# Attention over 16 heads: the projection of the keys in even steps, that of the queries in odd steps

## The reference, cut to the stage that changes

The model embeds 16 images of 288 tokens by 256 features, then runs an attention layer, a latent attention with experts, and a distance attention with experts. The change is in the first attention alone. The softmax runs over the index `i` of the keys.

## Time and profile before

| | before |
|---|---|
| median of three runs | 4593.21 us |
| profiled execution, its own time | 4588.79 us |
| its span | 4587.0 us |
| PE busy in the span | 3619.0 us (79%) |
| DVE busy | 2782.9 us (61%) |
| ACT busy | 2356.8 us (51%) |
| stretch 600 to 1000 us (attention): PE / DVE / ACT busy of 400 | 359.05 / 273.00 / 319.59 us |
| granted PE clock in that stretch | 0.97 |

### The profile page before, as it was taken

The page is one execution under the profiler, slowest core; times in us unless marked ns, Lnnn a source line. Parts: engine busy times, 40 slices in busy tenths (PEclk is TensorE's granted clock), DMA queues, the critical chain, the costliest instruction groups (busy, mean ns, idle before and its releaser), DMA issues. The chain is left out here.

```text
span 4587.0 us, 84237 instructions
## 1 busy us (share of the span) xinstructions
PE 3619.0 (79%) x26274; PEld 3214.4 (70%) x26274; DVE 2782.9 (61%) x6520; ACT 2356.8 (51%) x6032; POOL 973.5 (21%) x1371
## 2 busy tenths in 40 slices
PE   0188888888989978999999960997666129999989
PEld 0188888888888866777777750897444019899989
DVE  8366666666666665666666650665444764566656
ACT  0187877787777764555555530664222003344433
POOL 0011111111121110111111126222554016000034
PEclk9999999999999998999999985998677559999999
DMA  3722222222222220000000002564010011233333
GB/s 84 231 56 51 47 56 50 52 49 51 50 53 50 51 59 1 0 0 0 0 0 0 0 10 77 190 195 133 29 31 21 0 29 51 67 120 117 118 96 93
DMA packets 166607, 271.33 MB, mean 59 GB/s; under 512 B 28451, under 2 KB 101700, under 8 KB 165522
## 3 DMA queue, kind: packets, MB, share of 16 engines
q0 software_dynamic: 77088, 168.92, 14.0%
q1 hardware_dynamic: 74450, 88.04, 6.4%
q10 hardware_dynamic: 15008, 13.65, 0.9%
HBM read 124.04 MB, written 65.80 MB: 41 GB/s over the span
## 5 line engine op out<-in xcount | busy, mean ns | idle before, releaser
L878 POOL DMA_DIRECT2D k_t<-k_of_pair x524 | 268.2, 525 | 1262.5 <-DVE k_of_pair L1058 1213.9
L598 ACT ACTIVATE lat_prob<-lring,lat_neg_max 96x96 f32<-96x96 f32 (+2 forms) x795 | 275.9, 414 | 378.5 <-DVE lat_neg_max L631 378.5
L441 ACT ACTIVATE attn_prob<-ring,attn_neg_max 96x288 f32<-96x288 f32 x777 | 375.6, 490 | 173.2 <-DVE attn_neg_max L471 173.2
L412 PE MATMUL attn_p_t<-ident,attn_prob 96*96 96x96 f32 x2322 | 249.4, 255 | 156.3 <-DVE attn_prob_t L119 146.9
L466 ACT ACTIVATE attn_prob<-attn_prob,attn_inv_sum 96x288 f32<-96x288 f32 x774 | 354.8, 524 | 0.0
L412 PEld LDWEIGHTS attn_p_t<-ident,attn_prob 96*96 96x96 f32 x2322 | 217.7, 131 | 173.8 <-issue 172.9
L631 DVE TENSOR_REDUCE lat_neg_max<-lring 96x1 f32<-96x96 f32 (+2 forms) x795 | 234.9, 346 | 171.1 <-PE lring L554 167.0
L471 DVE TENSOR_REDUCE attn_neg_max<-ring 96x1 f32<-96x288 f32 x777 | 304.8, 443 | 4.4 <-PE ring L402 2.3
L571 PE MATMUL lat_p_o<-lat_prob_t,lv 96*32 96x288 f32 (+2 forms) x1578 | 305.8, 330 | 0.0
L402 PE MATMUL ring<-k_t,q_t 128*96 128x288 f32 x1554 | 272.9, 310 | 3.3 <-DMA k_t<-k_of_pair 2.2
L115 ACT ACTIVATE attn_prob_t<-attn_p_t 96x864 fp32r<-96x864 f32 x257 | 227.7, 886 | 92.2 <-PE attn_p_t L412 90.3
(11 more groups left out here) (420 smaller groups left out, 11543.2 us busy)
## 6 DMA issues: line engine op xcount, KB each, us to landing
k_t<-k_of_pair POOLq DMA_DIRECT2D x524, 144.0 KB, 2.9
ex_raw<-in_L_ffn_ew POOLq DMA_DIRECT2D x48, 512.0 KB, 4.4
xs<-zero_rows ACTq DMA_DIRECT2D x20, 640.0 KB, 8.7
ex_x<-xs SPq DMA_DIRECT2D x32, 384.0 KB, 5.8
ys<-ex_y SPq DMA_DIRECT2D x32, 384.0 KB, 2.6
ex_x<-xs SPq DMA_DIRECT2D x32, 360.0 KB, 5.3
ys<-ex_y SPq DMA_DIRECT2D x32, 360.0 KB, 4.7
sh_x<-rows SPq DMA_DIRECT2D x32, 288.0 KB, 3.8
```

The costliest lines, as they stand in the source:

```text
L412: mm = pe.transpose(self.p_t[:, at:at + TR], self.prob[:, hd % 2, j, TR * kt:TR * kt + TR], ident[0:TR, 0:TR])
L441: act.activation(self.prob[:, hd % 2, j], self.scores(hd, j), ACT.Exp, bias=self.neg_max[:, hd % 2, j:j + 1], accum_out=self.row_sum[:, hd ...
L598: act.activation(self.prob[:, hd % 2, self.row[j]:self.row[j] + TR * (j + 1)], self.place(hd, j), ACT.Exp, bias=self.neg_max[:, hd % 2, j: ...
L878: pool.dma_start(k_t[HD * half:HD * half + HD, m % 2, i], k_of_pair[HD * i:HD * i + HD, m % 2])\
```

```diff
-    qk_at = {hd: (hd + 4) // 2 for hd in steps if hd % 2 == 0}
+    k_at = {hd: (hd + 4) // 2 for hd in steps if hd % 2 == 0}
+    q_at = {hd: (hd + 3) // 2 for hd in steps if hd % 2}
...
-        order += [("q", qk_at[hd]), ("k", qk_at[hd])] if hd in qk_at else []
+        order += [("k", k_at[hd])] if hd in k_at else []
+        order += [("q", q_at[hd])] if hd in q_at else []
         order += [("v", v_at[hd], i) for i in range(2)] if hd in v_at else []
...
-    qk_full, v_full = Tally(sem("qk_full"), 2 * KE), Tally(sem("v_full"), 2 * KV)
+    q_full, k_full, v_full = Tally(sem("q_full"), KE), Tally(sem("k_full"), KE), Tally(sem("v_full"), 2 * KV)
+
+    def all_extra(k_parts, q_parts, v_parts):
+
+        extra = {hd: k_parts(m) for hd, m in k_at.items()} | {hd: q_parts(m) for hd, m in q_at.items()}
+        for hd, g in v_at.items():
+            extra[hd] = join(extra[hd], v_parts(g))
+        return extra
...
-            late = {hd: stack_keys(m) for hd, m in qk_at.items()}
+            late = {hd: stack_keys(m) for hd, m in k_at.items()}
...
-            def qk_parts(m):
+            def q_parts(m):
                 def parts(act, b):
-                    wait(act, qk_full, b, 2 * m + 1)
+                    wait(act, q_full, b, m + 1)
...
-                    wait(act, qk_full, b, 2 * m + 2)
+                return parts
+
+            def k_parts(m):
+                def parts(act, b):
+                    wait(act, k_full, b, m + 1)
...
-            extra = {hd: qk_parts(m) for hd, m in qk_at.items()} | {hd: v_parts(g) for hd, g in v_at.items()}
+            extra = all_extra(k_parts, q_parts, v_parts)
...
+            def project(n, w, full, m):
+                def pair(pe, b):
...
+                    u = at_use(n, m)
+                    ring.claim(pe, b, u)
+                    for k in range(KD):
+                        mm = matmul3(pe, ring.bank(u)[:, 0:S], parts(w, k, slice(128 * (m % KE), 128 * (m % KE) + 128)), parts(x_t, k),
+                                     k == 0, k == KD - 1)
+                    mm.then_inc(full.sem, 1)
+                return pair
+
+            project_k = lambda m: project("k", wk, k_full, m)
+            project_q = lambda m: project("q", wq, q_full, m)
...
-            extra = {hd: project_qk(m) for hd, m in qk_at.items()} | {hd: project_v(g) for hd, g in v_at.items()}
+            extra = all_extra(project_k, project_q, project_v)
```

More of the change, by code:

```diff
@@ L931, in _ @@
             x_parts(at_first)
-            qk_parts(KE)(act, -1)
-            qk_parts(KE + 1)(act, -1)
+            for m in range(KE, KE + 2):
+                k_parts(m)(act, -1)
+                q_parts(m)(act, -1)
             heads.act_exps(act, -1, NH)
             v_parts(KV)(act, -1)
-            extra = {hd: qk_parts(m) for hd, m in qk_at.items()} | {hd: v_parts(g) for hd, g in v_at.items()}
+            extra = all_extra(k_parts, q_parts, v_parts)
             heads.act_steps(act, -1, extra)
@@ L955, in turn_x @@
                     mm.then_inc(turned_x.sem, 1)
-            def project_qk(m):
-                def both(pe, b):
+            def project(n, w, full, m):
+                def pair(pe, b):
                     if m == KE:
                         wait(pe, x_low, b, KD)
[L961 to L968, removed]
+                    u = at_use(n, m)
[7 more added lines that the diff above has]
+            project_q = lambda m: project("q", wq, q_full, m)
             def project_v(g):
@@ L1025, in _ @@
             for m in range(KE, KE + 2):
-                project_qk(m)(pe, -1)
+                project_k(m)(pe, -1)
+                project_q(m)(pe, -1)
                 wait(pe, q_low, -1, m + 1)
@@ L1067, in parts, with k_parts @@
                     ins.then_inc(q_low.sem, 1)
+                return parts
+            def k_parts(m):
+                def parts(dve, b):
                     wait(dve, k_high, b, m + 1)
@@ L1107, in _ @@
             out = lambda m: (o_t[:, m % 4], bv[:, m % KE:m % KE + 1])
-            qk_parts(KE)(dve, -1)
-            qk_parts(KE + 1)(dve, -1)
+            for m in range(KE, KE + 2):
+                k_parts(m)(dve, -1)
+                q_parts(m)(dve, -1)
             heads.dve_first(dve)
             v_parts(KV)(dve, -1)
-            extra = {hd: qk_parts(m) for hd, m in qk_at.items()} | {hd: v_parts(g) for hd, g in v_at.items()}
+            extra = all_extra(k_parts, q_parts, v_parts)
             heads.dve_steps(dve, -1, out, extra)
```

## The result

| | before | after |
|---|---|---|
| median | 4592.76 us of 4 runs | 4441.74 us of 4 runs (4440.83 to 4455.89) |
| ratio | | 0.9675, 95% interval 0.9651 to 0.9699 |
| span of the profiled execution | 4587.0 us | 4438.6 us |
| PE, DVE, ACT busy in 600 to 1500 us | 806.01, 610.31, 716.12 us | 872.00, 681.39, 799.52 us |
| granted PE clock there | 0.96 | 1.00 |

A forecast was written before the change was run, and what follows sets the result against it. TensorE was taken to set the pace, busy 359 of 400 us. 64 waits shortened by 1.6 us give about 105 us, faster products behind them 20 us; forecast 4470 us, range 4420 to 4550.

The forecast's parts named there:

- The main cause: Attention loop, even step: VectorE waits 0.73 us for ScalarE's queries, then spends 1.05 us on their low part before the copy.
- The copy ends earlier: VectorE's low copy of the turn, in the attention loop, was to end 1.4 to 1.8 us earlier.
- The wait falls: TensorE's wait in the odd step without projection: from 2.24 to some 0.6 us, 64 times, about 105 us.
- a few tenths: Other odd step, queries on top of 1.02 us for values: next copy ends about as TensorE arrives, small loss possible.
- TensorE's moved products: About 0.8 us of TensorE's work moves from ahead of the waiting turn's step into the idle stretch; its sum stays the same.
- The clock: Turn and output products run longer right behind the idle stretch; some comes back, about 0.3 us each or 20 us.
- The way to a slower kernel: Queries plus values delay the next even step's turn 1.4 us, 1.2 us stay at the old place: about 4616 us; slower 0.07.

The follow-up runs named there:

- the run with half of the change: Against the kernel before, only the queries made in steps with hd % 4 == 0 move one step later, into the step with the wait; 4439.46 us, ratio 0.9662.

## Why the prediction was right

**The main cause.** Once in four steps TensorE's turn waited 2.24 us for VectorE to copy the turn before it out of PSUM. VectorE came to that copy late because, in the even step ahead, its list held the queries' low part: 0.73 us of waiting for ScalarE's high part and 1.05 us of work. The change puts that behind the copy. With the move made for these queries alone, the kernel took 4439.46 us, the whole gain (the full change: 4441.74 us, before: 4592.76 us); with the move made for the other queries alone it took 4612.13 us, and the wait was still there, 90.8 us in 39 times.

**The copy ends earlier, at the lower end of the forecast.** The prediction said 1.4 to 1.8 us. From the even step's turn to the start of the copy it was 3.76 us before and is 2.37 us after, 1.39 us less. It is not the full 1.8 us, in part because VectorE still waits for ScalarE there, 0.22 us for the keys.

**The wait falls, by a little more than forecast.** The prediction had the turn's wait fall from 2.24 to some 0.6 us, 105 us in all. TensorE's idle time per four steps fell from 2.41 to 0.64 us, 113 us in all. The turn that used to wait does so only once in 16 steps now, for 0.97 us, where VectorE also normalizes the next image. The rest is waits of 0.34 to 0.46 us at the turn of the next even step, behind the step with queries and values: the prediction had allowed for a few tenths there.

**TensorE's moved products are the lesser part.** The prediction named two things, VectorE's shorter list and 0.8 us of products moved into the stretch. With the move made for the queries that stood ahead of the wait, but their products left in the even step and only the evictions moved, the kernel took 4474.76 us: 118 of 153 us. At most 35 us depend on where the products stand, and some of that was a bank of the ring that this variant holds longer (9.8 us of waits in 900 us).

**The clock was the term that was mis-sized.** The prediction gave 20 us for turn and output products that run slowly right behind the idle stretch. It is twice that: TensorE's busy time for the same products fell by 0.62 us per four steps, 40 us. Behind one wait the granted clock was 0.50 in the turn and 0.75 in the output products, and it is 1.00 in both after the change. This was so behind half of the waits (20 falls of the clock at 39 waits in 900 us); there twelve output products took 3.60 to 4.29 us, behind the other waits 2.76 us where no product of the bias stands between them, as after the change. That the idle stretch is the cause, and not the banks or the transfers, was shown by filling it with products of no use in the kernel before: 4543.59 us, 49 us less, with the wait as long as it was. The prediction read 1.11 us for a turn instead of 0.91 and put turn and output products together at 0.3 us; it did not price the twelve output products by their row, whose 4.29 us stood in the trace. That the forecast of 4470 us still came within 28 us of the measured 4441.74 us rests on the wait, which was the larger term and was sized well.

The Trainium skill, "TensorE: Matmul & The Clock Gate", section "HAM oscillation — how this bites in real kernels", describes such a kernel: short bursts with a wait between them, in which the clock falls to half each time and every burst begins slow; its price is the throttled time times one half. The trace agrees on the two levels and on the slow start behind a wait, but not on each time: here it was about half of the waits. By the page's rule the mean clock of 0.96 over 23.08 us would cost 0.92 us per four steps, an estimate; measured were 0.62 us by busy time and 0.77 us by the run with the filled wait.

**Queries and values in one step did no harm.** The way to a slower kernel was that both together delay the next even step's turn by 1.4 us. It waits 0.34 to 0.46 us there. The move of these queries has no worth either: without it the kernel takes 4439.46 us, with it 4441.74 us, the same within the intervals; without it the few tenths are waited at the old turn (0.31 to 0.40 us in an ordinary group of steps). By itself, with the long wait still in place, it cost 19 us: TensorE was at its lower clock for 150 us of the loop instead of 109 us, most of it in three stretches of 13.6 us. Why the clock stayed low so long there is open.

## What to carry to other kernels

When an engine with much idle time ends the wait of the busiest one, look at what stands in its list ahead of the awaited instruction, and move what nobody needs yet behind it; it was the order of VectorE's list that counted here, not its load (busy for 2782.9 us before and 2790.0 us after). Then read the granted clock behind each wait of TensorE: here 1.77 us less of idle time gave back a further 0.62 us in the products that follow. Products of no use, put into a wait, show by themselves what that part costs.

## What the runs showed of the hardware

At waits of about 2 to 3 us TensorE's clock fell from 2.4 to 1.2 GHz, but only at 20 of 39 of them, and the length of the wait did not decide it: behind two waits of 2.01 us in neighbouring groups of steps the granted clock over turn and output products was 0.67 and 1.00. The loss came after the wait: in a stretch of 2.90 us without products the mean granted clock was still 0.96, in the turn behind it 0.50. Once low, the clock mostly rose again within the output products; in the run that moved only the other queries it stayed at 0.50 for 13.6 us of unbroken products. The shorter waits that remain, up to 1.4 us in the run with half of the change, left it at 1.00 on average over 900 us. Products that computed nothing useful made the kernel faster by 49 us.
